# Moving one Silu of ScalarE to an earlier step of a two-layer Mamba and expert kernel, and two gate products of VectorE with it

### What does this kernel compute?

```python
xz = einsum('bld,ed->ble', hidden_states, in_proj_w)
x, z = split(xz, 2, axis=-1)                 # 512 channels each
u = silu(conv(x) + conv1d_b)
x_dbl = u @ x_proj_w.T                       # dt_low, B_var, C_var
delta = softplus(dt_low @ dt_proj_w + dt_proj_b)
dA, dBu = exp(delta * A), delta * B_var * u  # 16 states per channel
h = dA * h + dBu                             # scan over 512 tokens
y = sum_n(h * C_var) + u * D_param
out = (y * silu(z)) @ out_proj_w
```

### What does the change do?

In all batches but the last of the second layer, the Silu of z moves on ACT from behind the decays of step 16 to behind those of step 12; the Silu of u stays at step 16. On DVE the gate of chunk 0 moves from step 18 to step 16 in these batches; it stays at 18 in the last batch. The gate of chunk 1 moves from step 20 to step 23 in all batches. The gates of chunks 2 and 3 stay.

```diff
-        DVE_AT = dict(gate=(18, 20, 27, 3), res=(23, 25), stats=26, expert=(5, 7))
+        DVE_AT = dict(gate=(None, 23, 27, 3), res=(23, 25), stats=26, expert=(5, 7))
...
+        ACT_AT["zs"], DVE_AT["first gate"] = (12, 16), (16, 18)
...
                         for c in range(C):
                             if s == ACT_AT["z"][c]:
                                 take_z(g, c)
-                        if s == ACT_AT["u"]:
+                        if s == ACT_AT["zs"][g == 2 * B - 1]:
                             gate_z(g)
...
                         if not by_pool(s):
                             read_out(g, s)
-                        for c in range(C):
+                        if s == DVE_AT["first gate"][g == 2 * B - 1]:
+                            gate(g, 0)
+                        for c in range(1, C):
                             if s == DVE_AT["gate"][c]:
                                 if c < C - 1:
                                     gate(g, c)
```

### What did one profiled run look like?

One profiled execution on the slowest core, in us unless ns is written; L12 is line 12 of the kernel. 1 busy time (PEld: TensorE's weight loads), 2 busy tenths in 40 slices (PEclk: granted clock), 3 DMA queues, 4 the chain that ended last, 5 costly groups with the idle time before them and its releaser, 6 DMA issues. The chain is left out here.

```text
span 2522.3 us, 27968 instructions
## 1 busy us (share of the span) xinstructions
PE 1840.9 (73%) x8792; PEld 906.2 (36%) x8792; DVE 1841.8 (73%) x1448; ACT 1346.0 (53%) x2495; POOL 1873.6 (74%) x1018
## 2 busy tenths in 40 slices
PE   6757767686676450999997667676767767676998
PEld 2112222232222130888884112222122222243665
DVE  4999999999999964000024889899999999996222
ACT  5757666675666520222232575766657576673232
POOL 3999999999999936980003899999999999992000
PEclk9888979888887665999998878787888878798999
DMA  6664545536454415796652545354363545540000
GB/s 179 172 159 98 126 104 119 125 94 142 110 134 101 101 45 196 256 316 186 200 162 73 146 102 129 90 133 116 87 154 90 126 101 135 125 113 34 34 33 26
DMA packets 193234, 313.39 MB, mean 124 GB/s; under 512 B 32065, under 2 KB 83649, under 8 KB 190802
## 3 DMA queue, kind: packets, MB, share of 16 engines
q1 hardware_dynamic: 186866, 284.56, 43.8%
q0 software_dynamic: 6240, 27.27, 3.0%
HBM read 251.99 MB, written 56.10 MB: 122 GB/s over the span
## 5 line engine op out<-in xcount | busy, mean ns | idle before, releaser
L595 POOL TENSOR_TENSOR dbu<-du_rep,rows_bc 128x1024 f32<-128x1024 f32 x512 | 1192.1, 2355 | 87.3 <-DVE du_rep L1531 38.6
L1477 DVE TENSOR_TENSOR_SCAN ring<-ring,dbu 128x1024 f32<-128x1024 f32 x384 | 876.3, 2282 | 20.4 <-ACT ring L843 20.4
L843 ACT ACTIVATE ring<-delta_rep,a_neg 128x512 f32<-128x512 f32 (+1 forms) x1024 | 658.4, 674 | 0.6
L1487 DVE TENSOR_TENSOR prod<-ring,rows_bc 128x1024 f32<-128x1024 f32 x384 | 469.9, 1224 | 13.2
L1208 PE MATMUL y<-prod,stack 128*32 128x512 f32 x2048 | 323.7, 762 | 100.3 <-POOL prod L607 67.8
L841 ACT ACTIVATE ring<-zero_col 128x1 f32<-128x1 f32 x512 | 87.4, 171 | 571.1 <-DVE prod L1487 522.4
L1477 DVE TENSOR_TENSOR_SCAN dbu<-ring,dbu 128x1024 f32<-128x1024 f32 x128 | 291.8, 2280 | 48.5 <-ACT ring L843 45.5
L607 POOL TENSOR_TENSOR prod<-dbu,rows_bc 128x1024 f32<-128x1024 f32 x128 | 301.1, 2352 | 20.9 <-DVE dbu L1477 20.9
L1204 PE MATMUL y<-u,skip 32*32 32x512 f32 x512 | 103.8, 894 | 220.8 <-DVE prod L1487 200.0
L1687 DVE TENSOR_TENSOR yt<-pj,b 128x512 f32<-128x512 f32 x23 | 15.9, 691 | 329.4 <-PE pj L1372 329.4
L1132 PE MATMUL pj<-xs,taps 32*32 32x509 f32 (+3 forms) x1792 | 202.1, 593 | 11.1 <-ACT xs L775 11.1
(11 more groups left out here) (219 smaller groups left out, 2517.6 us busy)
## 6 DMA issues: line engine op xcount, KB each, us to landing
delta_rep<-chunk_scratch SPq DMA_DIRECT2D x248, 256.0 KB, 4.6
du_rep<-chunk_scratch SPq DMA_DIRECT2D x248, 256.0 KB, 7.4
w<-in_W SPq DMA_DIRECT2D x46, 1024.0 KB, 5.7
rows_bc<-xdbl_scratch SPq DMA_DIRECT2D x256, 128.0 KB, 2.9
chunk_scratch<-delta SPq DMA_DIRECT2D x62, 256.0 KB, 2.1
chunk_scratch<-du SPq DMA_DIRECT2D x62, 256.0 KB, 2.4
bf_w<-in_up_w POOLq DMA_DIRECT2D x7, 1024.0 KB, 7.1
bf_w<-in_down_w POOLq DMA_DIRECT2D x7, 1024.0 KB, 8.4
```

Of the source, the lines that this page charges most:

```text
L595: nc.gpsimd.tensor_tensor(out=dbu[:, t % DBU, :, :], in0=du_rep[:, c % 2, i:i + 1, :].broadcast_to([P, 2, L]), in1=rows_bc[:, 0, 2 * j:2 * ...
L843: a = nc.scalar.activation(ring[:, s % 2, i, i:L], delta_rep[:, c % 2, q, i:L], ACT.Exp, scale=a_neg[:, c, q, 2 * j + i:2 * j + i + 1])
L1477: nc.vector.tensor_tensor_scan(out=term if by_pool(t) else decay, data0=decay, data1=term, initial=0.0, op0=ALU.mult, op1=ALU.add).then_in ...
L1487: nc.vector.tensor_tensor(out=prod[:, s % PRODS, :, :], in0=ring[:, s % 2, :, :], in1=rows_bc[:, 1, 2 * j:2 * j + 2, :], op=ALU.mult).then ...
```

### What were the times without the change?

| | us |
|---|---|
| time, median of 3 runs (lowest to highest) | 2530.14 (2524.78 to 2530.82) |
| the profiled execution, its time and its span | 2524.06, 2522.3 |
| busy PE, DVE, ACT, POOL | 1840.9, 1841.8, 1346.0, 1873.6 |
| scans of DVE, 512 of about 2.28 us | 876.3 + 291.8 |
| input terms of POOL, 512 of 2.355 us | 1192.1 |
| idle of DVE ahead of scans whose output goes to `dbu` (POOL steps), until ACT's decays, 15 times | 45.5 |
| idle of DVE ahead of the other scans, until ACT's decays, 21 times | 20.4 |

### Faster or slower?

The kernel needs nearly the same time, 0.27% less.

The kernel after takes 2521.05 us (median of 11 runs, 2517.29 to 2523.93), the kernel before 2528.31 us (median of 11 runs on the same chips). The ratio is 0.9973, with a 95% interval of 0.9965 to 0.9981: 0.27% faster, some 7 us, where 23 us were forecast. The profile before is of an execution of 2524.06 us, quicker than all eleven behind that median, so the two profiles lie only 3.0 us apart in span; they show where a batch gained and lost, and not the whole difference of the medians.

A forecast was written before the change was run, and what follows sets the result against it. DVE's scans were taken to set the pace, with POOL nearly as full. Gains of 2.4 us per batch less 0.6 to 0.8 left 1.7, in 14 batches 24 us, taken as 23: 2507 us, range 2500 to 2518.

The forecast's parts named there:

- 1.7 us in each of 14 batches: Net gain per batch after the loss at steps 13 and 14; over 14 batches 24 us.
- The gate of chunk 0 falls into the idle time: another 0.6 us.: DVE's gate behind step 18 moves into the idle left ahead of scan 17, gaining another 0.6 us per batch.
- the gate of chunk 1: Its move brings nothing, as ACT runs without a gap from step 21 into the decays of step 24.
- Moving the Silu of z lets the scan of step 17 start 1.8 us earlier.: At step 16 one Silu leaves ACT's chain ahead of the decays of step 17; scan 17 starts 1.8 us earlier.
- The Silu and its two table loads behind step 12 cost 0.6 to 0.8 us at steps 13 and 14.: ACT's added chain of about 5.8 us delays DVE by 0.4 us at step 13, about 0.2 at 14.
- The rival in which they cost 3 us a batch: Added table loads and late x outputs delay ACT beyond two steps; DVE loses 3 us per batch: 2540 us; slower 0.02.
- POOL may hold back some microseconds.: POOL, not busy for only 4.25 us of a batch, may limit the gain: 23 us taken instead of 24.
- The last batch of each layer gains nothing.: The last batch of each layer has no u to prepare, so it gains nothing.

### Why was the prediction wrong?

The direction was right, the size was not: 23 us were forecast and 7 measured. The forecast was 1.7 us in each of 14 batches; a batch of the first layer gained 0.66 us (108.86 to 108.20), one of the second 0.45.

**Main cause.** DVE's scans wait for ScalarE at steps 13, 17 and 24, and the forecast added up what a batch would gain as if each idle time could be had in full. Moving the Silu of z shortened the stretch up to the scan of step 17 by 1.31 us and lengthened the one up to the scan of step 13 by 0.65 us; the 0.6 us of the moved gate brought nothing, as the stretch from the scan of step 17 to that of step 24 stayed at 23.97 us. So 14 x 0.66 = 9 us were there to be had, not 24, and the second layer let through less of them still. POOL was not what held the steady batches of the first layer: with 4 us of its work per batch left out of the changed kernel they stayed at 108.21 us. It is the next limit, though, and it did cost the second layer some 4 us (below).

**"The gate of chunk 0 falls into the idle time: another 0.6 us."** This step failed. The 0.6 us left the stretch behind step 18 and came back as idle time ahead of the scan of step 24 (1.00 to 1.37 us). What sets that scan is ScalarE's work from the decays of step 20 to those of step 24, 18.14 us in both kernels (654.70 to 672.84, and 651.10 to 669.24). It starts when DVE's product of step 18 is done, ahead of the gate's old place. Inside it the old gate cost 0.33 us: ACT waited that long for the product of step 19. With the gate moved, that wait is gone, and ACT waits 0.36 us for PE's product with `w_dt` instead. ACT's timeline, before and then after:

```profile
654.70 0.17 ACT L841 ACTIVATE ring<-zero_col 128x1 f32<-128x1 f32 x1 [1.45 <-DVE prod L1487]
...
658.76 0.18 ACT L841 ACTIVATE ring<-zero_col 128x1 f32<-128x1 f32 x1 [0.33 <-DVE prod L1487]
...
672.84 1.28 ACT L843 ACTIVATE ring<-delta_rep,a_neg 128x512 f32<-128x512 f32 x2
```

```profile
651.10 0.17 ACT L842 ACTIVATE ring<-zero_col 128x1 f32<-128x1 f32 x1 [0.93 <-DVE prod L1488]
...
657.67 0.69 ACT L801 ACTIVATE du<-pj,chan 128x512 f32<-128x512 f32 x1 [0.36 <-PE pj L1149]
...
669.24 1.28 ACT L844 ACTIVATE ring<-delta_rep,a_neg 128x512 f32<-128x512 f32 x2
```

With the gates put back the kernel took 2520.76 us at a ratio of 0.9973, the same as with them moved, and in six of the first seven batches ACT waited the 0.33 us for DVE again. The forecast saw ScalarE's gapless work from step 21 to step 24 and used it for the gate of chunk 1, but did not ask what the decays of step 21 wait for. 14 x 0.6 = 8 us of the miss lie here.

**"Moving the Silu of z lets the scan of step 17 start 1.8 us earlier."** Right in kind, too large. 1.43 us came out of ACT's chain (from 9.83 to 8.40 us between the decays of step 16 and the scan of step 17), as the convolution output behind the moved Silu now waited 0.41 us for PE; the stretch from the scan of step 13 gained 1.31. 14 x 0.49 = 7 us of the miss lie here.

**"The Silu and its two table loads behind step 12 cost 0.6 to 0.8 us at steps 13 and 14."** Right: 0.56 idle ahead of the scan of step 13 and 0.65 in the stretch as a whole. From the first table load (624.95) to the scan of step 13 (630.93) the chain took 5.98 us, against 5.8 forecast; a small copy in between (0.1) was not counted. The rival in which they cost 3 us a batch (by its own terms 14 x 0.6 = 8 us slower, so 2538.5 rather than 2540 us) did not come about. The Trainium skill (ScalarE: Activation LUTs, What ACT_TABLE_LOAD costs) gives 2.66 us for a switch, 1.28 of it the load and the rest a drain. The trace agrees on the load (1.28 us) but shows no drain here: the load starts 0.02 us after the decays end and the Silu 1.29 us after the load starts. An estimate from the page's figures, 2 x 1.38 = 2.8 us, is what two switches would have cost beyond what they did.

**"POOL may hold back some microseconds."** The forecast allowed it 1 of 24 us. That was too small: with three of POOL's sums per batch (4 us) left out of the changed kernel it took 2515.97 us, a ratio of 0.9956 instead of 0.9973, some 4 us less. The gain lies in the second layer, where ACT's waits for the row from PE behind a sum of POOL's product fell from 12.6 to 3.5 us. And the forecast's period, 108.9 - 1.7 = 107.2 us, was below the average of every kernel with POOL's full work: 108.04 us without the Silu of z, 108.05 without the Abs, 108.16 without the table loads at step 12. Single batches ran in 107 us, and the ones behind them gave it back. Without the Silu of z the kernel took 2519.61 us, 8 us under the kernel before; with POOL's three sums left out as well it took 2503.35 us and 107.06 us per batch. Of the 4.25 us of the batch before in which POOL is not busy, 1.35 us are its wait for its own du, stored to DRAM and loaded again, 1.10 us stand ahead of an input term with nothing shown that it waited for, and the rest are gaps of up to 0.2 us between its instructions: little of it is slack.

**"The last batch of each layer gains nothing."** It gained nothing, but in the second layer it lost 2.4 us, where PE ran the first tile of the last network at a granted clock of 0.81 instead of 1.00 and started it later. That is one profiled execution each; the idle time at this place lies between 0.67 and 3.46 us in the other profiles, so the cause stays open.

### What carries over to other kernels?

Moving work into an idle stretch brings nothing when the next wait is set by a chain on another engine that keeps its length: look at where that chain starts, at every wait inside it, and at which path is the next longest once one wait is gone (here 0.33 us for DVE became 0.36 us for PE). Before summing gains per iteration, write down the round of every engine that is more than 95% busy, with its own waits, and cap the gain at the second slowest: here the forecast took 2.4 us of idle time per batch, and no kernel with POOL's full work gained more than 0.82 us on average. If an engine's in-order program puts a product for one engine behind a sum that waits for another, the slow one reaches places that its own waits don't show.

### What did the runs show of the hardware?

In this kernel PE came back slower from some waits. In the changed kernel the state sum behind a wait of 2.48 us for POOL took 3.61 us for 16 matmuls, where the same sum takes 1.92 us at other steps; the granted clock over it was 0.51, the lower level of 1.2 GHz, and 1.00 over the convolution at 631.6 to 638.6. Windows of the changed kernel (us, PE, PEld, DVE, ACT, POOL, clock, DMA share, GB/s):

```profile
631.60:638.60 7.00, 7.00 (x64) 2.24 (x64) 6.97 (x4) 5.06 (x11) 7.00 (x4) 1.00 0.40 100
641.10:644.60 3.50, 3.50 (x16) 0.68 (x16) 3.17 (x3) 3.48 (x5) 3.50 (x2) 0.51 1.06 219
```

PE's timeline there:

```profile
641.10 3.61 PE L1209 MATMUL y<-prod,stack 128*32 128x512 f32 x16 [2.48 <-POOL prod L608]
644.63 3.63 PE L1140 MATMUL pj<-u,w_x 128*48 128x512 f32 x8
```

So this late product of POOL cost ScalarE its own lateness and 1.7 us more (3.61 - 1.92), on the very stretch on which the row for the next batch waits. The product with `w_dt` that ScalarE waited for at step 21 shows the same: behind a wait of 2.89 us for ACT its second half took 3.75 us at a granted clock of 0.50, where the first half took 1.98 us at 1.00.
